# Four partial sums on VectorE, one copy and two evacuations on ScalarE put at other places in the order of a slice

## The diff under test

VectorE's third partial sum of a slice moves from behind its group 6 to behind its group 3. ScalarE's high copy of the pairs moves from just ahead of its group 5 to just ahead of its group 7. ScalarE's two evacuations of G, until now one after the other at group 3 of the slice after, are split: the first lies between groups 7 and 9 of the slice that makes it, the second stays at group 3 of the slice after. No operation is added or left out.

```diff
--- before.py
+++ after.py
@@ -49,7 +49,7 @@
 
     TERMS = [ACT_BEFORE[d][GROUPS] + 2 for d in range(D)]
 
-    SUM_AFTER = {1: (0,), 3: (1,), 6: (2, 3)}
+    SUM_AFTER = {1: (0,), 3: (1, 2), 6: (3,)}
     SUM_PARTS = 4
     SUM_WIDTH = H // SUM_PARTS
 
@@ -101,7 +101,7 @@
     X1_LO_AT = {1: (7, 1), 0: (15, 6)}
     Z0_AT = {1: (7, 7), 0: (15, 8)}
 
-    MID, MOVE_MID, HI_MID = 3, 2, 5
+    MID, MOVE_MID, HI_MID, G_EARLY = 3, 2, 7, 8
     MADE_MID, LO_MID = 1, 7
     BLOCK_FIRST, BLOCK_SLOTS = 7, 3
 
@@ -497,15 +497,14 @@
                         nc.scalar.activation(pairs_hi[0:rows, i % 2, :], pair_slot(chunk, i)[0][0:rows, :],
                                              ACT.Copy).then_inc(pair_hi, 1)
 
-                def evacuate_g(chunk, r):
-
-                    for g in (r, r + 1):
-                        after(act, g_ps, G_GROUPS * chunk + g + 1)
-                        after(act, y_ps, chunk)
-                        nc.scalar.activation(
-                            g_t[:, :, g::G_GROUPS],
-                            side[:, g % 2, 0:SAMPLES_PER_G * GCOLS].rearrange("p (b j) -> p j b", j=GCOLS),
-                            ACT.Copy).then_inc(g_ready, 1)
+                def evacuate_g(chunk, g):
+
+                    after(act, g_ps, G_GROUPS * chunk + g + 1)
+                    after(act, y_ps, chunk)
+                    nc.scalar.activation(
+                        g_t[:, :, g::G_GROUPS],
+                        side[:, g % 2, 0:SAMPLES_PER_G * GCOLS].rearrange("p (b j) -> p j b", j=GCOLS),
+                        ACT.Copy).then_inc(g_ready, 1)
 
                 def side_work(d):
 
@@ -529,9 +528,9 @@
                         nc.scalar.activation(xb[odd][:, n * q:n * (q + 1), :], side[:, 1, 0:n * FIELDS],
                                              ACT.Copy).then_inc(xb_ready, 1)
                     if mlp and e < 0:
-                        evacuate_g(c - 2, G_GROUPS - 2)
+                        evacuate_g(c - 2, G_GROUPS - 1)
                     if previous and G_FIRST <= e:
-                        evacuate_g(c - 1, 2 * (e - G_FIRST))
+                        evacuate_g(c - 1, 2 * (e - G_FIRST) + 1)
                     if mlp and e == Z2_SLICES[-1]:
                         after(act, z2_ps, c - 1)
                         nc.scalar.activation(z2_sb, side[:, 0, 0:P], ACT.Identity,
@@ -559,6 +558,8 @@
                     if not layer1:
                         move_x0(d)
                         side_work(d)
+                        if previous and G_FIRST <= d:
+                            evacuate_g(c - 1, 2 * (d - G_FIRST))
                         if following and d == X0T_SLICES[0] + 1:
                             act.wait_ge(x0t_ready, 2)
                             for n in range(PER_TILE):
@@ -586,6 +587,8 @@
                             move_x0(d)
                         if g == HI_MID:
                             pair_upper(d)
+                        if g == G_EARLY and previous and G_FIRST <= d:
+                            evacuate_g(c - 1, 2 * (d - G_FIRST))
                         if g not in ACT_GROUPS[d]:
                             continue
                         after(act, y_group, GROUPS * n + g + 1)
```

## The computation

```python
e = stack([tbl_f[ids[:, f]] for f in range(39)], axis=1)           # 1024 x 39 x 16
def cin(X0, Xi, W, b):                                             # H = 128
    return einsum('hjk,bjd,bkd->bhd', W.reshape(128, 39, -1), X0, Xi) + b[None, :, None]
X1 = cin(e, e, W0, b0); X2 = cin(e, X1, W1, b1); X3 = cin(e, X2, W2, b2)
z = concatenate([X1.sum(2), X2.sum(2), X3.sum(2)], axis=1)
y = relu(relu(concatenate([z, dense]) @ W_top1 + b_top1) @ W_top2 + b_top2) @ W_top3
```

## Where the time went without the edit

| what | value |
|---|---|
| median of 3 runs (lowest, highest) | 1473.16 us (1473.12, 1474.43) |
| the profiled execution's own time, and its span | 1474.51 us, 1472.7 us |
| PE busy | 1329.8 us, 90% of the span |
| DVE busy; ACT busy; POOL busy | 1080.6 (73%); 1075.1 (73%); 892.7 (61%) |
| DVE L706, one partial sum, x512 | 975 ns mean, 488.7 us busy |
| ACT L497, one high copy of pairs, x109 | 1076 ns mean, 117.3 us busy |
| ACT L505, one evacuation of G, x128 | 772 ns mean, 84.2 us busy |

### Profiler output for the unedited kernel

How to read it: one execution, slowest core, us unless ns; L and a number is a source line. 1 busy time by engine, 2 the same in 40 slices (tenths; PEclk the granted TensorE clock), 3 DMA queues, 4 the chain that set the end, 5 groups by cost and what they waited for, 6 DMA issues and landing times.

```text
span 1472.7 us, 23612 instructions
## 1 busy us (share of the span) xinstructions
PE 1329.8 (90%) x6157; PEld 1065.1 (72%) x6157; DVE 1080.6 (73%) x2678; ACT 1075.1 (73%) x3372; POOL 892.7 (61%) x663
## 2 busy tenths in 40 slices
PE   3189998999999999999989999999999999998986
PEld 3157776777788777887778777887778777876764
DVE  3058888888867887678766888679876888679930
ACT  2138787878867887688867888678876899677932
POOL 6758577767766678656766587666776276340111
PEclk8659999999999999999999999999999999999999
DMA  6242222212231222303231222312232122210010
GB/s 208 58 104 52 49 62 70 78 46 61 71 78 32 63 57 57 83 17 74 65 83 38 50 60 59 83 28 69 51 92 51 34 60 69 76 30 8 8 37 0
DMA packets 53452, 87.27 MB, mean 59 GB/s; under 512 B 15137, under 2 KB 37153, under 8 KB 52033
## 3 DMA queue, kind: packets, MB, share of 16 engines
q1 hardware_dynamic: 43172, 82.64, 20.9%
q0 software_dynamic: 9984, 2.58, 1.9%
q10 hardware_dynamic: 156, 0.48, 0.1%
HBM read 18.47 MB, written 8.39 MB: 18 GB/s over the span
## 4 chain that ended last, share of the span: by engine, by line
PE 49%; POOL 17%; issue 13%; DVE 12%; DMA 3%; ACT 3%; SPq 2%; ACTq 0%; POOLq 0%; DVEq 0%
PE ring L924 11%; PE ring L926 10%; PE ring L925 9%; POOL pairs L396 6%; DVE terms L751 5%; DVE x_s L706 5%; PE side L822 5%; POOL e_in L364 4%; POOL pairs_lo L407 4%; PE l_ps L809 3%; PE side L848 2%; PE l_ps L811 2%; PE l_ps L810 2%; POOL blocks L418 2%; DMA x_rep<-x_t 2%
## 5 line engine op out<-in xcount | busy, mean ns | idle before, releaser
L594 ACT ACTIVATE terms<-ring,e_both 128x128 f32<-128x128 f32 x2944 | 841.1, 394 | 269.0 <-PE ring L926 255.8
L751 DVE SCALAR_TENSOR_TENSOR terms<-ring,e_both,terms 128x128 f32<-128x128 f32 x1792 | 507.7, 343 | 179.4 <-PE ring L926 179.1
L924 PE MATMUL ring<-w_hi,x_hi 128*128 128x512 f32 (+1 forms) x1280 | 552.6, 432 | 56.6 <-DVE terms L751 43.1
L926 PE MATMUL ring<-w_hi,x_lo 128*128 128x512 f32 (+1 forms) x1280 | 503.1, 393 | 0.0
L925 PE MATMUL ring<-w_lo,x_hi 128*128 128x512 f32 (+1 forms) x1280 | 501.1, 391 | 0.0
L706 DVE TENSOR_REDUCE x_s<-terms 128x32 f32<-128x800 f32 x512 | 488.7, 975 | 0.2
L364 POOL DMA_INDIRECT e_in<-in_tbl,idx x312 | 305.9, 980 | 88.8 <-issue 78.8
L407 POOL TENSOR_TENSOR pairs_lo<-pairs,pairs_hi 117x1024 fp32r<-117x1024 f32 (+1 forms) x104 | 250.0, 2404 | 177.6 <-ACT pairs_hi L497 163.0
L924 PEld LDWEIGHTS ring<-w_hi,x_hi 128*128 128x128 f32 x1280 | 244.4, 191 | 147.1 <-DVE terms L751 72.7
L396 POOL TENSOR_TENSOR pairs<-x_rep,pairs 117x1024 f32<-117x1024 f32 (+1 forms) x104 | 249.9, 2403 | 106.9 <-DMA pairs<-x_t 106.9
L926 PEld LDWEIGHTS ring<-w_hi,x_lo 128*128 128x128 f32 x1280 | 243.3, 190 | 50.7
(11 more groups left out here) (64 smaller groups left out, 633.2 us busy)
## 6 DMA issues: line engine op xcount, KB each, us to landing
pairs<-x_t SPq DMA_DIRECT2D x312, 156.0 KB
x_scratch<-x_s SPq DMA_DIRECT2D x32, 256.0 KB, 2.6
x_r<-x_scratch SPq DMA_DIRECT2D x8, 1024.0 KB, 6.0
x_rep<-x_t SPq DMA_DIRECT2D x45, 156.0 KB
g_t<-in_L_rec_W SPq DMA_DIRECT2D x2, 2496.0 KB, 10.5
e_in<-in_tbl,idx POOLq DMA_INDIRECT x312
x_r<-x_t SPq DMA_DIRECT2D x8, 156.0 KB
wtop<-in_W_top SPq DMA_DIRECT2D x1, 768.0 KB
```

The costliest lines, as they stand in the source:

```text
L594: last = nc.scalar.activation(term(d, ACT_BEFORE[d][g] + i), twos(ring[:, (GROUPS * d + g) % RING, i * H:(i + 1) * H]), ACT.Copy, scale=e_ ...
L751: nc.vector.scalar_tensor_tensor(out=acc, in0=y, scalar=e_of[:, j, d:d + 1], in1=acc, op0=ALU.mult, op1=ALU.add).then_inc(dve_unit, 1)
L924: nc.tensor.matmul(acc, x1_hi[:, x], w1_hi[:, w], start=True, stop=False)
L926: nc.tensor.matmul(acc, x1_lo[:, x], w1_hi[:, w], start=False, stop=True).then_inc(y_group, 1)
```

## Forecast, written ahead of the run

It took TensorE, busy 90% of the span, to bound the kernel. Gains of 0.38 + 0.9 = 1.3 us per chunk, about 10 us over 8 chunks, gave 1463 us, range 1453 to 1473.

## Measured

The kernel now needs 2.4% less time.

| | before | after |
|---|---|---|
| median | 1473.8 us | 1437.32 us (1436.17 to 1438.52) |
| ratio, 95% interval | | 0.9758 (0.9746 to 0.977) |
| the profiled execution's own time, its span | 1474.51 us, 1472.7 us | 1436.21 us, 1434.4 us |

What follows compares the result with a forecast made beforehand.

Steps and rivals of the forecast that it cites:

- That the sum fits into the idle time ahead of group 6, and that group 8 comes 0.9 us earlier: VectorE: one sum, about 0.9 us of 1.87, fits into 1.01 us idle (1.47 in slice 6), so group 8 comes earlier.
- Per chunk that is 0.38 + 0.9 = 1.3 us; over 8 chunks about 10 us: TensorE's 0.38 us stall at group 2 goes; VectorE's stretch without idle time from slice 6 starts and ends 0.9 us earlier.
- That slices 8 to 14 give little: In slices 8 to 14 TensorE has enough work of its own, so little comes; no size given.
- Only its waits can be won: TensorE: only waits can be won, 43.1 us in 42 waits on VectorE's groups, 10.6 us on ScalarE's.
- Nothing for ScalarE's moves: ScalarE's moves bring groups 5 and 4 forward, but at slice 15 VectorE's group 8 binds soon after: 0 us.
- The strongest way to the other side: GpSimd's low part delayed, TensorE waits about 1 us in 13 pair slices per chunk: 1481 us; slower by over 0.2%: 0.14.

## Afterwards

### Why the prediction was wrong: the way was right, the size was read from one chunk

The main cause of the 36 us is the place of VectorE's third partial sum. Moved alone, it made the kernel 23.7 us faster (1450.8 against 1474.5 us). VectorE empties some of TensorE's PSUM banks, one with each of its groups 1, 3, 6 and 8 of a slice, and between them it sums results of the slice before in four parts. Ahead of the change two sums, 1.87 us, lay between its groups 6 and 8; TensorE could not start group 2 of the next slice before group 8 had left its bank, and waited 43.1 us in all for VectorE's groups. With one sum behind group 6, that wait is 22.3 us. It is a matter of dose: with three sums there the wait was 102.4 us and the kernel took 1533 us; with one sum behind group 6 and the fourth behind group 8 the wait was 13.0 us, and the kernel took 1457 us, with ScalarE waiting 91.1 us for the later sums.

- **That the sum fits into the idle time ahead of group 6, and that group 8 comes 0.9 us earlier:** right. Group 8 starts 1.94 us behind group 6 instead of 2.82. Slices 5 and 6, to which the prediction's 1.3 us a chunk belong, became 1.6 us shorter with the sum moved alone (8.85 + 10.44 against 8.58 + 9.11).
- **"Per chunk that is 0.38 + 0.9 = 1.3 us; over 8 chunks about 10 us":** this is the step that failed. The 0.38 us are one stall of TensorE at group 2 that goes, the 0.9 us a stretch of VectorE without idle time that starts earlier; both were read from slices 5 to 7 of one chunk and multiplied by eight. The sum moved alone won 23.7 us instead of 10. The same stall, 0.7 us, also stood behind slice 2, and in the first chunk behind most slices, where TensorE has less other work (8.48 us busy in slice 10 against 9.27 us in that of chunk 2) and comes to group 2 earlier. With the sum moved alone slices 2 and 3 became 1.0 us shorter a chunk, and the first chunk 6.5 us (149.1 to 142.6). That slices 8 to 14 give little was right for slices 9 to 14 of the later chunks and wrong for the first chunk, where slices 10 to 14 became 0.9 us shorter each. The total of TensorE's waits for VectorE stood in the profile as 43.1 us in 42 occurrences; eight stalls of 0.38 us are 3 us of them, and the prediction did not ask where the other 40 lay. The total alone would not have done either: 18 us of it lay at group 2 of slice 8, where after the change 14 us still stood.
- **"Only its waits can be won":** too narrow. TensorE's idle time fell by 22.1 us in the profiled executions, and its busy time by 16.2 us with the same matmuls. A part of this is its clock, whose granted mean rose from 0.965 to 0.972. How much of the 36 us hangs on the clock was not separated; 11 us is an upper estimate, worked out in the last section.
- **Nothing for ScalarE's moves:** wrong. The high copy's move alone won 7.6 us, the split of G's evacuations alone 3.4 us. The prediction looked for ScalarE's waits in slice 15, where VectorE binds right behind; but of the 10.6 us that TensorE waited for ScalarE's groups before, 4.8 us lay in slice 8. The copy counts there: with the sum moved, ScalarE waited 1.27 us for a product that a DMA had made late, with group 5 behind the copy in its order, and TensorE's group 9 stalled 1.86 us behind that. The sum's move made this worse (slice 8 went from 9.7 to 10.7 us) by bringing TensorE to it earlier, and the copy's move took it away (8.7 us). Both together won 33.7 us; the three parts alone add up to 34.6, and the whole change won 36 in its own comparison, so little of the gain hangs on the combination.
- **The strongest way to the other side, that the later high copy delays the pairs' low part:** it exists, but small. TensorE's wait for the low part rose from 9.0 to 13.2 us, with slice 9 half a microsecond longer; the prediction's 1481 us needed a loss of 18 us (8 us more than the 10 us won).

The Trainium skill, "Perfetto Trace Analysis", section "Optimization Strategy", says that the same gap repeating on the engine that should be saturated can mean too little SBUF or PSUM for the next tile. The trace before has such a gap, 0.70 us in each of the slices 10 to 14 of the first chunk; with the same four banks it went when one of them was released earlier. More banks were not tried. VectorE was busy 73% of the span before and 75% after: over the whole span it was not short of time, only late at one place.

### What to carry to other kernels

Where engines share a ring of buffers, the place of work in an engine's own program order is a cost of its own: put long operations for which nobody waits soon where the engine would idle, and not between two releases of a buffer. An operation that can wait for a DMA belongs behind work whose operands are already there. When pricing such a move, first list the releasing wait over the whole kernel, stage by stage, and compare the sum with its total; one chunk in the middle is not the kernel. The total is no bound for the gain, since the move can also change TensorE's clock and lengthen other waits.

### What the runs showed of the hardware

A stall can cost more than its own length, because the clock granted to TensorE fell behind some of them. The two lines below are the windows (window: length, busy us and instructions of PE, PEld, DVE, ACT, POOL, then the granted clock, DMA share, GB/s) over slice 0 of the second chunk, before the change and with the sum moved alone:

```profile
253.60:265.00 11.40, 11.26 (x45) 9.04 (x46) 7.98 (x21) 6.84 (x23) 8.71 (x6) 0.85 0.25 64
```

```profile
247.20:257.10 9.90, 9.73 (x45) 7.94 (x46) 8.01 (x21) 6.84 (x23) 9.12 (x7) 1.00 0.31 77
```

Both hold 45 matmuls. Ahead of the first window TensorE had waited 2.18 us for group 8, and its next matmuls took 0.63 us where later ones took 0.40; ahead of the second it had waited 1.33 us, and the clock stayed at full speed. The granted clock was 0.85 in the mean of the first window, that is, 1.2 GHz in a part of it and 2.4 GHz in the rest, and it took 1.5 us longer. So at this place about 1.5 of the 23.7 us were the slower clock and not the wait itself.

The length of the wait does not settle it alone. Before the change TensorE waited 2.2 to 2.6 us at group 2 of slice 8 in each of the eight chunks; the mean granted clock of that slice was 0.83 in four of them and 1.00 in the other four. Nor does a lower clock always cost its full worth: in chunks 1 to 6 this slice took 9.87 us at 0.83 and 9.6 us at 1.00, because at the full clock TensorE waited about 1 us for ScalarE later in the slice.

Over the whole execution the mean granted clock was 0.965 before and 0.972 after. With the two levels 1.2 and 2.4 GHz that makes 103 and 80 us at the lower one (the missing share of the clock, times the span, times two). Had TensorE worked through all of this time, the 23 us fewer would be worth 11 us, so 11 us is an upper estimate of what the clock gave of the gain.

The Trainium skill, "TensorE: Matmul & The Clock Gate", Part 1, says that the throttled state is the default and that activity releases it; the fall right behind a wait agrees with that. What decides which waits are followed by a lower clock was not tested.
